# A recommendation model on one core: three columns a transpose, x from two PSUM banks, later flips

**Profile.** How to read it: one execution, slowest core, us unless ns; L and a number is a source line. 1 busy time by engine, 2 the same in 40 slices (tenths; PEclk the granted TensorE clock), 3 DMA queues, 4 the chain that set the end, 5 groups by cost and what they waited for, 6 DMA issues and landing times.

```text
span 601.8 us, 17898 instructions
## 1 busy us (share of the span) xinstructions
PE 550.2 (91%) x7993; PEld 525.1 (87%) x7993; DVE 241.9 (40%) x611; ACT 217.2 (36%) x419; POOL 396.5 (66%) x421
## 2 busy tenths in 40 slices
PE   0997449999899999999999999899999999999998
PEld 0685339989899999999999899899999999899997
DVE  6864643654441433253334244244325333424111
ACT  1676213634242523242343234152324233332222
POOL 5777777777777777777777777777777777700000
PEclk9999658999999999999999999999999999999999
DMA  6645656997347343833364334634383336400410
GB/s 130 153 124 123 120 127 179 325 378 240 55 78 240 54 55 56 262 56 55 54 200 118 54 54 106 213 55 57 53 263 56 54 55 182 136 7 3 161 50 0
DMA packets 34736, 71.33 MB, mean 119 GB/s; under 512 B 8043, under 2 KB 23930, under 8 KB 30642
## 3 DMA queue, kind: packets, MB, share of 16 engines
q0 software_dynamic: 13312, 27.29, 27.6%
q1 hardware_dynamic: 20632, 42.72, 20.5%
q10 hardware_dynamic: 718, 0.21, 0.2%
HBM read 61.78 MB, written 8.40 MB: 117 GB/s over the span
## 4 chain that ended last, share of the span: by engine, by line
POOL 57%; PE 20%; issue 19%; DVE 2%; DMA 1%; ACT 0%; DVEq 0%
POOL gathered L496 57%; PE acc L748 18%; PE unit L805 1%; DVE rows L612 1%; PE bank L787 1%; DMA gathered<-table,row_of 1%; DVE feats L504 0%; ACT h L655 0%; DVE h L553 0%; PE bank L762 0%; ACT acc L656 0%; PE unit L812 0%; PE bank L772 0%; DVE rows L608 0%; DVE feats L503 0%
## 5 line engine op out<-in xcount | busy, mean ns | idle before, releaser
L496 POOL DMA_INDIRECT gathered<-table,row_of x416 | 395.8, 951 | 129.6 <-issue 126.5
L748 PE MATMUL acc<-h,wt 128*128 128x256 f32 (+1 forms) x2232 | 298.6, 290 | 5.9 <-DVE h L553 5.0
L748 PEld LDWEIGHTS acc<-h,wt 128*128 128x128 f32 x2232 | 278.2, 191 | 13.4 <-DVE h L553 7.3
L655 ACT ACTIVATE h<-acc,bias 128x256 fp32r<-128x256 f32 (+1 forms) x104 | 51.1, 491 | 242.1 <-PE acc L748 242.1
L553 DVE TENSOR_TENSOR h<-acc,h 128x256 fp32r<-128x256 f32 (+1 forms) x104 | 45.7, 441 | 226.9 <-ACT acc L656 220.5
L748 PE MATMUL acc<-x,wt 128*128 128x256 f32 (+2 forms) x768 | 99.2, 290 | 1.8 <-DVE x L539 1.4
L748 PEld LDWEIGHTS acc<-x,wt 128*128 128x128 f32 (+2 forms) x768 | 96.3, 197 | 2.6 <-DVE x L539 1.9
L805 PE MATMUL unit<-feats 128*27 128x26 f32 x4096 | 53.0, 194 | 10.9 <-issue 8.6
L805 PEld LDWEIGHTS unit<-feats 128*27 128x27 f32 x4096 | 44.9, 107 | 20.6 <-issue 9.9
L693 ACT ACTIVATE feats<-bank 128x512 f32<-128x512 f32 (+1 forms) x56 | 56.7, 1098 | 16.6 <-PE bank L787 16.1
L787 PE MATMUL bank<-eye,gathered 128*128 128x128 f32 x416 | 53.7, 280 | 8.6 <-DMA gathered<-table,row_of 8.5
(11 more groups left out here) (52 smaller groups left out, 158.5 us busy)
## 6 DMA issues: line engine op xcount, KB each, us to landing
wt<-split_t SPq DMA_DIRECT2D x21, 1024.0 KB
raw<-w_t SPq DMA_DIRECT2D x17, 512.0 KB
split_t<-wt SPq DMA_DIRECT2D x8, 1024.0 KB, 9.5
gathered<-table,row_of POOLq DMA_INDIRECT x416, 3.4
wt_fourth<-split_t SPq DMA_DIRECT2D x1, 1024.0 KB, 5.3
wt_fifth<-split_t SPq DMA_DIRECT2D x1, 1024.0 KB
raw<-w_d SPq DMA_DIRECT2D x1, 512.0 KB
feats<-xT SPq DMA_DIRECT2D x4, 104.0 KB
```

Of the source, the lines that this page charges most:

```text
L496: nc.gpsimd.indirect_dma_start(gathered[:, t % SLOTS, c, :], None, table, bass.IndirectOffsetOnAxis(row_of[:, t, c:c + 1], 0)).then_inc(ga ...
L655: nc.scalar.activation(parts[0], source, ACT.Relu, bias=b)
L748: mm = nc.tensor.matmul(result, strip[0:height, a, k, :], given[0:height, b, k, :], start=(n == 0 and (a, b) == (0, 0)), stop=(n == len(bl ...
```

**Starting point.**

| what | value |
| --- | --- |
| time, median of 3 runs (lowest to highest) | 604.77 us (603.72 to 606.36) |
| the profiled execution's own time | 603.96 us |
| its span | 601.8 us |
| mean granted clock of TensorE | 0.974 |
| PE busy | 550.2 us, 91% |
| POOL busy | 396.5 us, 66% |
| DVE busy | 241.9 us, 40% |
| ACT busy | 217.2 us, 36% |

**Reference program.**

```python
fm = emb_table[jnp.arange(26)[None, :], cat_idx]            # (B, 26, 128)
h = relu(dense_x @ Wd1 + bd1)                               # 13 -> 512
h = relu(h @ Wd2 + bd2)                                     # 512 -> 256
dense = relu(h @ Wdf + bdf)                                 # 256 -> 128
Z = concatenate([fm, dense[:, None, :]], axis=1)            # (B, 27, 128)
S = einsum('bie,bje->bij', Z, Z)
x = concatenate([S[:, iu, ju], dense], axis=-1)             # 351 + 128
x = relu(x @ Wt1 + bt1)                                     # t1: 479 -> 1024
x = relu(x @ Wt2 + bt2)                                     # t2: 1024 -> 1024
x = relu(x @ Wt3 + bt3)                                     # t3: 1024 -> 512
x = relu(x @ Wt4 + bt4)                                     # t4: 512 -> 256
return sigmoid(x @ Wo + bo)
```

**Patch.** The turned columns are grouped by three: after (1, 2) the groups are (3, 4, 5), (6, 7, 8) and so on to (24, 25, 26). The three members of a group go to three areas of `rows`, so that one instruction writes all three, and nine instructions turn a tile instead of fourteen. The three blocks of x follow the areas. The stack's first block is transposed into one PSUM bank and the other two into a second bank; each of these two pieces has its own signal to ACT, its own copy and its own subtract on DVE. `NEXT_AT` moves steps of the second tile: in parts 1 to 6 its flips stand before strips 16 and 18 (15 and 16 before), its pairs before 19, 19, 20, 20 (17, 18, 18, 19), its stack behind the last strip, 22 (21); part 0 has its own list.

```diff
-SHORT, LONG = [2] + list(range(3, 15)), [1] + list(range(15, FEATS))
+TURNS = [(1, 2)] + [(m, m + 1, m + 2) for m in range(3, FEATS, 3)]
+ONE, FIRST = 0, 1
+AREAS, AREA = 3, FIRST + sum(group[-1] for group in TURNS) + J - CATS
+PLACE = {m: FIRST + area * AREA + sum(g[-1] for g in TURNS[:n]) for n, group in enumerate(TURNS) for area, m in enumerate(group)}
...
-X_COLUMNS = [slice(LONG_AT, LONG_AT + P), slice(LONG_AT + P, LONG_END), slice(ONE, SHORT_END)]
+X_COLUMNS = [slice(ONE, PLACE[CATS - 2] + CATS), slice(PLACE[2], PLACE[CATS - 1] + CATS), slice(PLACE[5], PLACE[CATS] + CATS)]
...
-NEXT_AT = [(8, 9, 10, 11, 12, 13, 15, 15, 16, 17, 18, 18, 19, 21) for _ in PARTS]
-NEXT_AT[0] = (9, 10, 12, 13, 14, 15, 17, 16, 17, 18, 18, 19, 19, 22)
+NEXT_AT = [(8, 9, 10, 11, 12, 13, 15, 16, 18, 19, 19, 20, 20, 22) for _ in PARTS]
+NEXT_AT[0] = (9, 10, 12, 13, 14, 15, 17, 17, 18, 19, 20, 20, 21, 22)
...
+STACKED = (slice(0, 1), slice(1, 3))
...
-        stack_in = unit[:, 0, 0:3 * P].rearrange("p (k w) -> p k w", k=3)
+        stack_in = [unit[:, n, 0:(ks.stop - ks.start) * P].rearrange("p (k w) -> p k w", w=P) for n, ks in enumerate(STACKED)]
...
                 if kind == "stack":                                   # VectorE
-                    dve.wait_ge(stack_high, now["stack"] + 1)
                     cols = tile_columns(step)
-                    nc.vector.tensor_tensor(x[:, 1, 0:3, cols], stack_in, x[:, 0, 0:3, cols].bitcast(F32),
-                                            ALU.subtract).then_inc(low_y, 1)
+                    for n, ks in enumerate(STACKED):
+                        dve.wait_ge(stack_high, len(STACKED) * now["stack"] + n + 1)
+                        nc.vector.tensor_tensor(x[:, 1, ks, cols], stack_in[n], x[:, 0, ks, cols].bitcast(F32),
+                                                ALU.subtract).then_inc(low_y, 1)
...
-                    for n, (few, many) in enumerate(zip(SHORT, LONG)):
+                    for n, group in enumerate(TURNS):
                         if n:
-                            dve.wait_ge(rows_step, (len(SHORT) - 1) * tile + n)
-                        if n == 0:
-                            for m in (few, many):
-                                final_turn = nc.vector.transpose(rows[:, PLACE[m]:PLACE[m] + J], products[:, m - 1])
-                        else:
-                            step_out = PLACE[many] - PLACE[few]
-                            to = bass.AP(rows[:].tensor, PLACE[few], [[COLUMNS, P], [step_out, 2], [1, J]])
-                            final_turn = nc.vector.transpose(to, products[:, few - 1:many:many - few])
-                        if n < len(SHORT) - 1:
+                            dve.wait_ge(rows_step, (len(TURNS) - 1) * tile + n)
+                        to = bass.AP(rows[:].tensor, PLACE[group[0]], [[COLUMNS, P], [AREA, len(group)], [1, J]])
+                        final_turn = nc.vector.transpose(to, products[:, group[0] - 1:group[-1]])
+                        if n < len(TURNS) - 1:
                             final_turn.then_inc(rows_step, 1)
...
                 if kind == "stack":                                   # ScalarE
-                    act.wait_ge(stack_done, now["stack"] + 1)
-                    nc.scalar.activation(x[:, 0, 0:3, tile_columns(step)], stack_in, ACT.Copy).then_inc(stack_high, 1)
+                    for n, ks in enumerate(STACKED):
+                        act.wait_ge(stack_done, len(STACKED) * now["stack"] + n + 1)
+                        nc.scalar.activation(x[:, 0, ks, tile_columns(step)], stack_in[n], ACT.Copy).then_inc(stack_high, 1)
...
                 if kind == "stack":                                   # TensorE
                     pe.wait_ge(rows_made, now["stack"] + 1)
-                    for k, cols in enumerate(X_COLUMNS):
-                        mm = nc.tensor.transpose(stack_in[0:X_HEIGHTS[k], k, :], rows[:, cols], eye[:])
-                    mm.then_inc(stack_done, 1)
+                    for n, ks in enumerate(STACKED):
+                        for k in range(ks.start, ks.stop):
+                            mm = nc.tensor.transpose(stack_in[n][0:X_HEIGHTS[k], k - ks.start, :], rows[:, X_COLUMNS[k]], eye[:])
+                        mm.then_inc(stack_done, 1)
```

More of the change, by code:

```diff
@@ L28 @@
 SLOTS = 2
-SHORT, LONG = [2] + list(range(3, 15)), [1] + list(range(15, FEATS))
[L32 to L36, removed]
-X_COLUMNS = [slice(LONG_AT, LONG_AT + P), slice(LONG_AT + P, LONG_END), slice(ONE, SHORT_END)]
+TURNS = [(1, 2)] + [(m, m + 1, m + 2) for m in range(3, FEATS, 3)]
+ONE, FIRST = 0, 1
+AREAS, AREA = 3, FIRST + sum(group[-1] for group in TURNS) + J - CATS
+PLACE = {m: FIRST + area * AREA + sum(g[-1] for g in TURNS[:n]) for n, group in enumerate(TURNS) for area, m in enumerate(group)}
+COLUMNS = AREAS * AREA + FIRST
+X_COLUMNS = [slice(ONE, PLACE[CATS - 2] + CATS), slice(PLACE[2], PLACE[CATS - 1] + CATS), slice(PLACE[5], PLACE[CATS] + CATS)]
 X_HEIGHTS = [c.stop - c.start for c in X_COLUMNS] + [E]
@@ L50, in row_of_x @@
         return PAIRS + E + 1
-    j = next(m for m in SHORT + LONG if PLACE[m] <= at < PLACE[m] + m)
+    j = max((m for m in PLACE if PLACE[m] <= at), key=PLACE.get)
     i = at - PLACE[j]
+    if i >= j:
+        return PAIRS + E
     return sum(FEATS - 1 - r for r in range(i)) + j - i - 1
@@ L184, in counts @@
     return {"spread": int(kind == "spread"), "stack": int(kind == "stack"),
-            "acc": int(kind == "strip"), "out": int(kind == "out"), "split": int(split),
+            "acc": int(kind == "strip"), "out": int(kind == "out"),
+            "split": len(STACKED) if kind == "stack" else int(split),
             "piece": int(kind == "piece"),
@@ L238, in made_at @@
         made = None
+        if s[0] == "stack" and LAYERS[layer][0] == "x" and s[2] == 1:
+            return SO_FAR[n]["split"] + (1 if k == 0 else 2)
         if s[0] == "spread":
             made = ("h1", s[2])
-        elif s[0] == "stack":
-            made = ("x", k if s[2] == 1 else None)
         elif s[0] == "strip":
@@ L598, in _ @@
                     if tile:
-                        dve.wait_ge(stack_done, tile)
+                        dve.wait_ge(stack_done, len(STACKED) * tile)
                     else:
                         dve.wait_ge(rows_set, 1)
-                    for n, (few, many) in enumerate(zip(SHORT, LONG)):
+                    for n, group in enumerate(TURNS):
                         if n:
-                            dve.wait_ge(rows_step, (len(SHORT) - 1) * tile + n)
-                        if n == 0:
-                            for m in (few, many):
-                                final_turn = nc.vector.transpose(rows[:, PLACE[m]:PLACE[m] + J], products[:, m - 1])
-                        else:
-                            step_out = PLACE[many] - PLACE[few]
-                            to = bass.AP(rows[:].tensor, PLACE[few], [[COLUMNS, P], [step_out, 2], [1, J]])
-                            final_turn = nc.vector.transpose(to, products[:, few - 1:many:many - few])
-                        if n < len(SHORT) - 1:
+                            dve.wait_ge(rows_step, (len(TURNS) - 1) * tile + n)
+                        to = bass.AP(rows[:].tensor, PLACE[group[0]], [[COLUMNS, P], [AREA, len(group)], [1, J]])
+                        final_turn = nc.vector.transpose(to, products[:, group[0] - 1:group[-1]])
+                        if n < len(TURNS) - 1:
                             final_turn.then_inc(rows_step, 1)
```

**Forecast.** It took TensorE and GpSimd's gathers to run almost level, so at most TensorE's few gaps could be won. Costs of 1 and 1.3 us against gains of 1.1 and some 1.2 us summed near zero: 604.2 us, range 601.0 to 607.6.

**Outcome.** Faster: a run takes 0.69% less time than it did.

The changed kernel took 601.6 us (median of 20 runs, 598.84 to 610.11) against 605.58 us for the kernel before (20 runs beside it); the ratio is 0.9931 with a 95% interval of 0.9911 to 0.9951, so the kernel is 0.69% faster, about 4.2 us. Ratios here are taken over undisturbed executions alone, medians over all.

A forecast was written before the change was run, and what follows sets the result against it.

The forecast's parts named there:

- no change: Whole kernel: time within 0.5% of the kernel before, chance 0.55.
- the side that the forecast held less likely: Whole kernel: faster by over 0.5%, chance 0.24.
- the strongest way to a faster kernel: Steady parts: new x wait mostly hidden, and later flips let TensorE run ahead by what it no longer waits, about 600 us.
- some 1.2 us: TensorE's waits for gathers: the later flips remove some 1.2 us of them.
- the new wait for the turns: End of part 0: last pairs one t4 strip later, 2.9 us of turns against 1.6 us of cover, +1.3 us.
- The sum, near zero: Whole kernel: +1 us and +1.3 us against 1.1 us at the start and some 1.2 us of gather waits.
- The turns: VectorE: nine turns, some 300 ns for three columns, take about 2.9 us instead of 3.70 us.
- The new wait for x at a part boundary: Before the next part's t1: only three matmuls cover the chain behind the stack, 0.7 us of new waiting.
- the wait of 0.4 to 0.6 us for t3's last strip: Steady part, before t4: the last pairs now stand there and cover the wait of 0.56 us.
- 1 us for all of them: Steady part boundaries: net +0.15 us each, counted seven times, +1 us.
- The gain at the start: First part's end: 0.8 us less for turns, once, with the 0.53 us x wait also touched; 1.1 us in the sum.

**Why the prediction was right and where it was off.**

The forecast was 604.2 us with a range of 601.0 to 607.6 us and "no change" as the likeliest outcome; measured were 601.6 us, 0.69% less than before. The time lies in the range, near its lower end, and on the side that the forecast held less likely.

**Main cause.** The gathers on GpSimd set the pace of the kernel before, and the change moves the last flips of each second tile, which wait for them, two t3 strips later, so that some 6 us less work lies behind the last landing. (A flip is the transpose of a gathered block.) Followed back from the last instruction, the chain of work that ended last leads through the gathers for 57% of the span before and for 17% after. With the flips of parts 1 to 6 alone put back the changed kernel took 603.5 us, a ratio of 0.9978 (0.9956 to 1.0000) to the kernel before, against 0.9931 (0.9911 to 0.9951) with the later flips: by the middle values two thirds of the gain, about 2.8 of 4.2 us; with the flips put back the chain leads through the gathers for 65% of the span. The old kernel with every second gather left out, from the third tile on, fell to 601.0 us (ratio 0.9936) with no other change. So by the medians the gathers cost about 4 us; their pace and their DMA traffic, halved with them, were not told apart. The fastest executions fit a limit set by the pace: none of 67 of the kernel before took less than 603.05 us, while nine of ten with half the gathers did.

**The step that failed.** The prediction saw that TensorE and the gathers run almost level and even named, as the strongest way to a faster kernel, that later flips let TensorE run ahead; but in its sum it priced the later flips by the waits for gathers that the trace before shows in the steady part, "some 1.2 us". That term was mis-sized: the flips' place alone was worth some 2.8 us, and half the gathers gave the old kernel 0.64%, 3.9 us. A wait for a pacemaker shows only how far the follower had got ahead when they met. With half the gathers, two parts in which TensorE had no wait over 0.4 us took 64.3 and 64.1 us, against 65 us for a part's gathers, so it could win back less than a microsecond a part. By this reading a delay from another cause (waits of 1 to 2 us that the profile ties to nothing) is slow to be made good, which no run shows by itself, and a gain is cut off at the next landing. What counts is the landing of the last gather plus the work behind its flip. With the new turns and pieces at the old places the last flips stood waiting for that landing until 529.37 us, and 72.0 us of work behind it made the span of 601.4 us; the span of the kernel before was 601.8 us.

**A second term that was mis-sized.** For the end of part 0 the sum adds 1.3 us, the new wait for the turns. That wait came, 1.33 us, but two waits that the kernel before has at the same place are gone, 0.59 us for t3's last strip and 0.92 us for x:

```profile
157.16 2.06 PE L748 MATMUL acc<-h,wt 128*128 128x256 f32 x15 [0.59 <-DVE h L553]
...
160.82 1.35 PE L748 MATMUL acc<-x,wt 128*128 128x256 f32 x9 [0.92 <-DVE x L539]
```

So the end of part 0 became 0.2 us cheaper, not 1.3 us dearer. The sum, near zero, was wrong by these two terms and the time still lay in the range, because the range reached 3.8 us below the 604.77 us known before; that it held says little for the sum.

**What it had right.** The turns: 2.9 us for nine was forecast, 2.80 us measured, with 284 ns for three columns. The new wait for x at a part boundary: 0.7 us forecast, 0.3 to 0.6 us measured, and the wait of 0.4 to 0.6 us for t3's last strip went in exchange, so the steady parts came out near zero (1 us for all of them was forecast; it is six boundaries, not seven, since part 0 has its own term). The gain at the start: 1.1 us forecast; the wait for the turns fell by 1.0 us (3.04 for 4.00 us) and that of 0.53 us for x is gone.

The two profiled executions differ by more at the start: t1 of part 0 began 2.9 us earlier (85.66 for 88.58 us) and the next layer 5.8 us earlier (98.90 for 104.69 us). Much of this is not the change: the kernel with the old turns and the new places, whose code up to there is that of the kernel before, began t1 at 86.01 us and the next layer at 102.19 us. The granted clock from 91 to 100 us was 0.71 before, 0.84 in that kernel and 1.00 after. In the changed kernel 3.52 and 0.76 us of what was gained went into waiting for the gathers of part 0; the second strip of part 1 began only 0.8 us earlier (161.55 for 162.37 us).

TensorE's timeline there with the old turns at the new places:

```profile
86.01 0.99 PE L748 MATMUL acc<-x,wt 128*128 128x256 f32 x3
...
102.19 3.05 PE L748 MATMUL acc<-h,wt 128*128 128x256 f32 x24
```

and the stretch that shows the clock, in the kernel before (the figure behind the fifth engine, GpSimd, is the granted clock):

```profile
91.00:100.00 9.00, 8.87 (x55) 8.67 (x54) 4.30 (x12) 3.53 (x7) 6.87 (x8) 0.71 0.62 148
```

and after:

```profile
91.00:100.00 9.00, 8.66 (x73) 8.45 (x72) 4.43 (x12) 3.78 (x8) 6.87 (x8) 1.00 0.85 248
```

**What the parts are worth.** The new turns and pieces at the old places took 604.04 us (ratio 0.9982, 0.9948 to 1.0017): no gain that can be told from none. The new places with the old turns took 623.69 us (ratio 1.0268, 1.0206 to 1.0331). Neither half wins; together they do. The shorter turns and the x in two pieces, which no run parts, are what lets the steps stand late: without them TensorE waits up to 1.13 and 0.82 us at a steady part boundary, and behind two of the boundaries the granted clock falls.

**What stays open.** The third of the gain that remains with the flips put back (ratio 0.9978, an interval that reaches 1.0000) was not taken apart. With half the gathers in both, the changed kernel took 599.05 us and the old one 601.0 us; the intervals of their ratios overlap, so what the turns, pieces and pairs win by themselves, some 2 us by these medians, is not settled. With the flips of part 0 put back too, the kernel took 606.12 us (1.0027), above the 604 to 605.6 us that the gathers' pace would give, and its one profile shows no wait for gathers in the steady parts; it shows a fallen clock behind a wait of 1.59 us at the end of part 0, but whether that holds for its other executions was not measured.

**What to carry to other kernels.**

Where two engines run level, don't price the slower one by the waits that the trace shows: take the time at which its last result lands, add the work that lies behind its use, and compare this sum with the span. If they agree within a microsecond or two, look to moving that use later in the order, to a faster producer, or to less work behind the use; the first two were tried here and won, and what was won ahead of the landing was lost in waiting. Before a step is moved late, check that the chain behind it (here pairs, turns, stack, copy, subtract) still fits ahead of its reader.

**What the runs showed of the hardware.**

In the kernel with the old turns at the new places TensorE waited 1.08 and 0.82 us, close together, at 422 to 424 us, and its granted clock was 0.58 in the next 6 us and 0.85 in the 6 us after. It fell too behind 1.13 and 0.81 us at 491 to 493 us (0.69 from 491 to 497 us, 0.74 from 497 to 503 us). Behind 0.81 and 0.81 us at 225 to 227 us it stayed at 1.00, and so it did behind 2.22 and 0.82 us at 159 to 161 us: the length of such waits alone does not decide it. Executions of that kernel spread from 615 to 627 us; whether by the number of such falls was not measured.

A turn of 32 x 32 blocks from PSUM costs VectorE 194 ns for one column, 250 ns for two and 284 ns for three: the third added 34 ns, 32 elements at about one a nanosecond. The Trainium skill's page "VectorE: DVE Perf Modes" (Specifications) gives the engine 0.96 GHz, which with one element a cycle would be 33 ns for 32 elements, as an estimate; the third column agrees, the second (56 ns) does not.

A gather of 128 rows holds GpSimd for 0.95 us and follows the one before at 1.25 us; in the kernel before the idle time between two gathers was at most 0.3 us, but for one wait at the start. The Trainium skill's page "DMA: Bandwidth & Descriptors" (SWDGE vs HWDGE vs iDMA) says that descriptors of DMAs issued from GpSimd are computed by software on it; that this is what fills the 0.95 us no run here shows.
